# Attention with 16 heads: which of two score products gets paired PSUM banks, and how many heads one exp or one maximum covers

### Which function is being tuned?

```python
x = x + _L0_attn_b_ref(_layernorm(x, axis=-1), Wq, Wk, Wv)

def _L0_attn_b_ref(content, Wq, Wk, Wv):
    b, n, d = content.shape
    Q = (content @ Wq).reshape(b, n, HEADS, HEAD_DIM)
    K = (content @ Wk).reshape(b, n, HEADS, HEAD_DIM)
    V = (content @ Wv).reshape(b, n, HEADS, HEAD_DIM)
    scores = jnp.einsum('bqhd,bkhd->bhqk', Q, K) / math.sqrt(HEAD_DIM)
    alpha = jax.nn.softmax(scores, axis=-1)
    alpha = jnp.where(causal, alpha, 0)       # after the softmax
    return jnp.einsum('bhqk,bkhd->bqhd', alpha, V).reshape(b, n, d)
```

### Which lines change?

The two kinds of scores swap their buffers. Shifted scores get two pairs of banks: two matmuls (two heads) fill a pair, one exp reads both, and the semaphores count pairs. Query scores get two single banks: one matmul fills one, one maximum of 128x512 reads it, and the semaphores count single scores. The order of matmuls on TensorE stays the same.

```diff
--- before.py
+++ after.py
@@ -1602,8 +1602,8 @@
         oT = sb("oT", [P, T])
         rec = sb("rec", [P, 4, HG])
         on = sb("on", [P, 4, HG, HD])
-        qp = ps("qp", [P, 2, 2, T])
-        kp = ps("kp", [P, 2, T])
+        qp = ps("qp", [P, 2, T])
+        kp = ps("kp", [P, 2, 2, T])
         po = ps("po", [P, T])
         pn = ps("pn", [P, 4, P])
         id0, id_ready, v_zero, ones_made, krows_made = map(sem, ("id0", "id1", "vz", "one", "krow"))
@@ -1647,7 +1647,7 @@
         def _(sp):
             def load(j, r, n):
 
-                wait(sp, k_done, j * 16 - 48)
+                wait(sp, k_done, j * 8 - 24)
                 sp.sem_inc(passed, 1)
                 for x in (0, 1):
                     src = qk_parts[bass.ds(n, 1), x, r * HG:r * HG + HG].rearrange("o h r t -> r (o h) t")
@@ -1715,7 +1715,7 @@
 
             def split(j, e):
 
-                pool.wait_ge(mx_done, j * 8 + 8)
+                pool.wait_ge(mx_done, j * 16 + 16)
                 pool.sem_inc(passed, 1)
                 for s in (0, 1):
                     nc.gpsimd.tensor_copy(big[:, s], mx[:, e, s]).then_inc(part_done, 1)
@@ -1730,7 +1730,7 @@
                     split(i + 1, (g + 1) % 2)
                 for s in range(4):
                     kb = 3 - s
-                    pool.wait_ge(ex_done, i * 16 + 4 * s + 4)
+                    pool.wait_ge(ex_done, i * 8 + 2 * s + 2)
                     wait(pool, pv_done, i * 4 + s - 1)
                     pool.sem_inc(passed, 1)
                     nc.gpsimd.affine_select(out=low[:, s % 2], in_=al[:, s, :, kb * P:kb * P + P], compare_op=ALU.is_ge, fill=0.0,
@@ -1751,26 +1751,27 @@
 
                 if c == 0:
                     pe.wait_ge(qk_loaded[r], n * LOADS + LOADS)
-                wait(pe, mx_done, j * 8 + c - 1)
-                for s in (0, 1):
-                    h, qb = divmod(2 * c + s, 4)
-                    mm = nc.tensor.matmul(qp[:, c % 2, s], qk[0:R3, r, 0, h, qb * P:qb * P + P], qk[0:R3, r, 1, h, :], start=True, stop=True)
-                mm.then_inc(s_done, 1)
-
-            def shifted(i, r, n, s, h):
-
-                w, kb = 4 * s + h, 3 - s
+                wait(pe, mx_done, j * 16 + c - 1)
+                h, qb = divmod(c, 4)
+                nc.tensor.matmul(qp[:, c % 2], qk[0:R3, r, 0, h, qb * P:qb * P + P], qk[0:R3, r, 1, h, :],
+                                 start=True, stop=True).then_inc(s_done, 1)
+
+            def shifted(i, r, n, s, k):
+
+                w, kb = 2 * s + k, 3 - s
                 if w == 0:
                     pe.wait_ge(row_loaded[r], n * 16 + 16)
-                wait(pe, ex_done, i * 16 + w - 1)
-                nc.tensor.matmul(kp[:, w % 2], qk[0:R3 + 3, r, 1, h, kb * P:kb * P + P], qk[0:R3 + 3, r, 0, h, :],
-                                 start=True, stop=True).then_inc(k_done, 1)
+                wait(pe, ex_done, i * 8 + w - 1)
+                for h in (2 * k, 2 * k + 1):
+                    mm = nc.tensor.matmul(kp[:, k, h % 2], qk[0:R3 + 3, r, 1, h, kb * P:kb * P + P], qk[0:R3 + 3, r, 0, h, :],
+                                          start=True, stop=True)
+                mm.then_inc(k_done, 1)
 
             def values(i, r2, s):
 
                 kb = 3 - s
                 a, b = kb * P, kb * P + P
-                pe.wait_ge(ex_done, i * 16 + 4 * s + 4)
+                pe.wait_ge(ex_done, i * 8 + 2 * s + 2)
                 if s == 0:
                     wait(pe, o_put, i)
                     pe.wait_ge(v_done, i * 2 + 2)
@@ -1806,10 +1807,10 @@
                 first = isinstance(i, int) and i == 0
                 for s in range(4):
                     for k in (0, 1):
-                        for h in (2 * k, 2 * k + 1):
-                            shifted(i, g, n, s, h)
+                        shifted(i, g, n, s, k)
                         if ahead(i, 2):
-                            scores(i + 2, (g + 2) % G, n + (g + 2) // G, 2 * s + k)
+                            for c in (4 * s + 2 * k, 4 * s + 2 * k + 1):
+                                scores(i + 2, (g + 2) % G, n + (g + 2) // G, c)
                         if k == 0 and s > 0:
                             values(i, g % 2, s - 1)
                         elif k == 0 and not first:
@@ -1820,7 +1821,7 @@
                         turn_out(i - 1, i + 2 if ahead(i, 1) else NG)
 
             for j in (0, 1):
-                for c in range(8):
+                for c in range(16):
                     scores(j, j, 0, c)
             turn_max(0, 0)
             rows(pe, group)
@@ -1832,10 +1833,10 @@
             nc.vector.memset(qk[R3:R3 + 3, :, 1].rearrange("s r h q -> s r (h q)"), 1.0).then_inc(krows_made, 1)
 
             def maximum(j, e, c):
-                dve.wait_ge(s_done, j * 8 + c + 1)
+                dve.wait_ge(s_done, j * 16 + c + 1)
                 if c == 0:
                     wait(dve, mx_turned, j - 1)
-                nc.vector.tensor_reduce(mx[:, e, 0, 2 * c:2 * c + 2], qp[:, c % 2], AX_X, ALU.max, negate=True).then_inc(mx_done, 1)
+                nc.vector.tensor_reduce(mx[:, e, 0, c:c + 1], qp[:, c % 2], AX_X, ALU.max, negate=True).then_inc(mx_done, 1)
 
             def put_row(j, r, n):
                 dve.wait_ge(mx_turned, j + 1)
@@ -1856,19 +1857,19 @@
                 nc.vector.tensor_tensor(cols, cols, on[:].rearrange("p t h d -> p t (h d)"), ALU.add).then_inc(add_done, 1)
 
             def group(i, g, n, e):
-                for c in range(8):
+                for c in range(16):
                     if ahead(i, 2):
                         maximum(i + 2, g % 2, c)
-                    if c == 4 and not (isinstance(i, int) and i == 0):
+                    if c == 8 and not (isinstance(i, int) and i == 0):
                         if g == 1:
                             dve.wait_ge(x_loaded[e], n // 2 * 16 + 16)
                             dve.sem_inc(passed, 1)
                         normalise(i - 1, (g - 1) % G, e if g else 1 - e)
-                    if c == 2 and ahead(i, 1):
+                    if c == 4 and ahead(i, 1):
                         put_row(i + 1, (g + 1) % G, n + (g + 1) // G)
 
             for j in (0, 1):
-                for c in range(8):
+                for c in range(16):
                     maximum(j, j, c)
             put_row(0, 0, 0)
             rows(dve, group, pair=True)
@@ -1886,11 +1887,10 @@
             def group(i, g, n, e):
                 for s in range(4):
                     wait(act, pv_done, i * 4 + s - 3)
-                    for h in range(HG):
-                        w = 4 * s + h
-                        act.wait_ge(k_done, i * 16 + w + 1)
-                        nc.scalar.activation(al[:, s, h], kp[:, w % 2], ACT.Exp).then_inc(ex_done, 1)
-                        if w == 3 and not (isinstance(i, int) and i == 0):
+                    for k in (0, 1):
+                        act.wait_ge(k_done, i * 8 + 2 * s + k + 1)
+                        nc.scalar.activation(al[:, s, 2 * k:2 * k + 2], kp[:, k], ACT.Exp).then_inc(ex_done, 1)
+                        if s == 0 and k == 1 and not (isinstance(i, int) and i == 0):
                             put_out(i - 1)
 
             rows(act, group)
```

### What does the profiler show before the change?

The page is one execution under the profiler, slowest core; times in us unless marked ns, Lnnn a source line. Parts: engine busy times, 40 slices in busy tenths (PEclk is TensorE's granted clock), DMA queues, the critical chain, the costliest instruction groups (busy, mean ns, idle before and its releaser), DMA issues. The chain is left out here.

```text
span 8521.9 us, 154633 instructions
## 1 busy us (share of the span) xinstructions
PE 7335.1 (86%) x53608; PEld 3812.4 (45%) x53608; DVE 4561.6 (54%) x7512; ACT 3735.7 (44%) x5940; POOL 2963.3 (35%) x2952
## 2 busy tenths in 40 slices
PE   6777599999999999998846997889999999872799
PEld 3444244444444444444525664533333333341666
DVE  4666355555555555555644115667777777654311
ACT  3444344444444444444540123446666666543011
POOL 0000556665666666662100330022222222220133
PEclk9999799999999999999975999989999999986699
DMA  8677423322222332212520115633333333251111
GB/s 108 140 148 140 71 37 50 45 36 41 36 41 36 46 45 41 36 26 76 177 75 24 52 52 157 206 105 85 85 83 83 85 85 84 74 166 60 30 53 47
DMA packets 1263301, 653.21 MB, mean 77 GB/s; under 512 B 665302, under 2 KB 1244380, under 8 KB 1261404
## 3 DMA queue, kind: packets, MB, share of 16 engines
q1 hardware_dynamic: 1244508, 597.32, 31.9%
q0 software_dynamic: 18432, 50.36, 1.9%
HBM read 360.37 MB, written 285.54 MB: 76 GB/s over the span
## 5 line engine op out<-in xcount | busy, mean ns | idle before, releaser
L292 DVE TENSOR_TENSOR acc<-acc,state 128x1024 f32<-128x1024 f32 x1024 | 1262.0, 1232 | 1451.2 <-PE acc L222 1451.2
L307 ACT ACTIVATE state<-acc 128x1024 f32<-128x1024 f32 x1024 | 1048.0, 1023 | 1525.6 <-PE acc L246 1525.6
L1838 DVE TENSOR_REDUCE atmx<-atqp 128x2 f32<-128x1024 f32 x1024 | 1252.1, 1223 | 404.8 <-PE atqp L1757 350.8
L1892 ACT ACTIVATE atal<-atkp 128x512 f32<-128x512 f32 x2048 | 1114.3, 599 | 681.6 <-PE atkp L1766 680.2
L246 PE MATMUL acc<-dm,kr 64*128 64x256 f32 x8192 | 1204.8, 414 | 0.5 <-DVE dm L294 0.5
L192 POOL TENSOR_SCALAR kz<-kbuf,negq 128x512 f32<-128x512 f32 x256 | 647.8, 2530 | 1074.8 <-PE acc L246 1052.0
L246 PEld LDWEIGHTS acc<-dm,kr 64*128 64x128 f32 x8192 | 729.3, 192 | 491.9 <-issue 440.0
L236 PE MATMUL sq<-state,qz 128*32 128x256 f32 x8192 | 667.7, 399 | 161.6 <-issue 161.6
L198 POOL TENSOR_SCALAR kr<-krow,rowaq 128x512 f32<-128x512 f32 x512 | 791.7, 1596 | 0.0
L1736 POOL TENSOR_SCALAR_AFFINE_SELECT atlow<-atal 128x512 f32<-128x512 f32 x512 | 324.8, 634 | 1214.0 <-ACT atal L1892 1214.0
L1766 PE MATMUL atkp<-atqk 99*128 99x512 bf16 x2048 | 693.2, 388 | 53.6 <-DMA atqk<-atrow 3.9
(11 more groups left out here) (332 smaller groups left out, 10151.6 us busy)
## 6 DMA issues: line engine op xcount, KB each, us to landing
qk_dram<-prparts SPq DMA_DIRECT2D x384, 128.0 KB
atqk<-qk_dram SPq DMA_DIRECT2D x256, 192.0 KB, 3.0
atqk<-qk_dram SPq DMA_DIRECT2D x256, 128.0 KB, 2.9
v_rows_dram<-parts SPq DMA_DIRECT2D x32, 768.0 KB, 4.2
b_rows_dram<-parts SPq DMA_DIRECT2D x32, 768.0 KB, 6.7
rows<-v_rows_dram SPq DMA_DIRECT2D x64, 384.0 KB
rows<-b_rows_dram SPq DMA_DIRECT2D x128, 192.0 KB
xt<-in_L_attn_a_x_dram SPq DMA_DIRECT2D x32, 512.0 KB, 7.2
```

Source lines behind the costliest of these rows:

```text
L292: nc.vector.tensor_tensor(acc[:, u], acc[:, u], state[:, par, u], ALU.mult).then_inc(scaled_ready[u], 1)
L307: nc.scalar.activation(state[:, 1 - par, u], acc[:, u], ACT.Tanh).then_inc(state_ready[u], 1)
L1838: nc.vector.tensor_reduce(mx[:, e, 0, 2 * c:2 * c + 2], qp[:, c % 2], AX_X, ALU.max, negate=True).then_inc(mx_done, 1)
L1892: nc.scalar.activation(al[:, s, h], kp[:, w % 2], ACT.Exp).then_inc(ex_done, 1)
```

### What were the times without the change?

| | before |
|---|---|
| median of 3 runs | 8529.83 us (8525.99 to 8534.01) |
| profiled execution | 8523.57 us, span 8521.9 us |
| PE (TensorE) busy, whole span | 7335.1 us (86%) |
| DVE (VectorE) busy, whole span | 4561.6 us (54%) |
| ACT (ScalarE) busy, whole span | 3735.7 us (44%) |
| 6200 to 6400 us, inside the attention | PE 194.67, DVE 154.32, ACT 128.50, POOL 57.33 us of 200; granted clock 1.00 |

### What happened to the run time?

The kernel now needs 1.2% more time.

The changed kernel takes 8624.83 us (median of 4 runs, 8619.61 to 8642.84), against 8527.91 us of the kernel before in the same runs: a ratio of 1.0118, with a 95% interval of 1.0102 to 1.0134.

What follows compares the result with a forecast made beforehand. The prediction took TensorE's program order in the attention, a loop of 3.54 us per step, as the bound. Values starting 0.33 us later over 512 steps (169 us) plus 13 us for normalising gave 8710 us, range 8650 to 8775.

Steps and rivals of the forecast that it cites:

- the direction: Whole kernel: the change makes it slower, chance 0.91, against 0.06 for faster and 0.03 for the same.
- the wait for exps goes: Attention, half k = 0: the second shifted score no longer waits for two single exps of 0.54 us each.
- faster case: Attention: maxima overlap enough to leave the loop, the removed wait of nearly 0.5 us per step counts; about 8290 us, chance 0.06.
- ScalarE's saved work lies off the path: Attention: the change cuts ScalarE's work, but that work is not on the path; no time was counted for it.
- two maxima enter the loop: Attention, query scores of k = 0: with single banks the second must wait for both maxima of k = 1.
- The length of two maxima in series: Attention, VectorE: a maximum over 512 estimated at 0.70 us in sequence, so two end 2.29 us into the step.
- a start: Attention step: the first maximum could begin about 0.45 us after the query scores, which start at 0.44 us.
- a release and last score: Attention, behind the two maxima: 0.06 us for the release and 0.3 for the last score, values starting near 2.65.
- Normalising between two maxima: Attention, VectorE: 1.1 us of work between two maxima adds perhaps 0.1 us per group, 13 us.
- Two terms of the same sign: Attention: 0.70 us per maximum in series, and normalising at perhaps 0.1 us per group, 13 us; both add time.

### Why the direction held and the size missed

**Main cause.** The change exchanges one wait for a longer one. A step is a quarter of a group's work on TensorE, counted from the first shifted score behind the values; it opens with the half k = 1. Before, TensorE's step of 3.54 us ran through two exps of one head each: the shifted scores of half k = 0 waited for those of half k = 1 to be read out of two single banks. After, it runs through two maxima: the query scores of half k = 0 wait for those of half k = 1 to be read out of two single banks, and the values stand behind them in TensorE's order. Two exps took 1.08 us and began 0.43 us into the step; two maxima take 1.28 us (the second starts 0.60 us after the first and lasts 0.68) and begin at 0.86. Less work stands behind them on TensorE (one score, 0.32 us to the values, where a shifted score and two query scores stood before, 0.75 us), but that makes up for only a part: the values start 2.53 us into a step instead of 2.32. That is 0.21 us in each of the 504 steps that make query scores, 106 us, and the attention grew by 103.3. With one maximum per score but four banks for the query scores the kernel took 8528.93 us, 1.0006 times the kernel before; with two banks 8624.83, 1.0118 times. The banks that the query scores lost are the cause.

**That the wait for exps goes: right.** It was put at nearly 0.5 us a step. Before, the loads of the shifted scores waited 335.8 us for exps in 1700 us of the attention; in the changed kernel the trace puts none of their waits down to an exp. That this was a real gain, only covered, shows with maxima over 256 of the 512 keys: the kernel took 8427.33 us (one run), and two of the four steps of a group 3.21 us, below the 3.54 of before. That it would be worth nearly 0.5 us in every step, as the forecast's faster case of about 8290 us counted, is not shown: the other two steps stop at 3.59 us, where the values wait for ScalarE's copy of the outputs, and at 3.50, where TensorE turns the outputs, and with 384 keys they stopped at the same times.

**That ScalarE's saved work lies off the path: right.** With one exp per head put back in the changed kernel's banks it took 8625.29 us, no different from 8624.83. The Trainium skill (Perfetto Trace Analysis, Optimizing Scalar/DVE Operations) says that larger operations can improve throughput if the engine is saturated. ScalarE was not (1160.57 us busy in the 1860 us around the attention of the kernel before), and the runs agree.

**That two maxima enter the loop: right.** With maxima over 384 of the 512 keys, each 0.132 us shorter, the kernel took 8526.85 us (one run), and a step without copy or turn of the outputs fell by 0.27 us, which is two of them. VectorE's amount of work was not the cause: the same 2048 maxima cost nothing with four banks.

**The length of two maxima in series: wrong, and this is the step that failed.** The forecast took 0.70 us for each from start to start, so that the last score of half k = 0 would start 2.35 us into the step and the values 2.65. Measured: the first maximum starts at 0.86 (0.89 forecast), the second 0.60 us after the first, the last score is released at 2.21 and the values start at 2.53. Two maxima take 1.28 us where the sum had 1.40, and that is the 0.12 us too much per step; a start put 0.03 us too late and a release and last score put 0.03 us too short cancel. As the length of one row 0.70 was close (684 ns); as the distance to the next it was 0.10 too long. It was laid between an elementwise operation over 256 columns, 0.42 us, and a line of the timeline that merges two maxima over 1024 into 2.54 us, read as 1.27 us each in sequence. But those two were not back to back: the second began 1.32 us after the first, when its scores had come. The start of the attention, where maxima do follow each other, stood in the same trace of the kernel before:

```profile
5592.95 18.90 DVE L1838 TENSOR_REDUCE atmx<-atqp 128x2 f32<-128x1024 f32 x16
```

Sixteen in 18.90 us with a mean row of 1.22 are 1.18 us from start to start, less than one row: the next instruction begins before the row of the last one ends. The Trainium skill (Perfetto Trace Analysis, Optimizing Scalar/DVE Operations) says that the write-acknowledgement half of an instruction's profiled latency overlaps with the next instruction. The trace of the changed kernel agrees that rows overlap: rows of 684 ns, 0.60 us apart. With 1.18 in place of 1.27 the same interpolation would have given 0.67, so the line of before shows that there is an overlap, but not all of it.

**Normalising between two maxima, 13 us: wrong.** The forecast added 0.1 us a group for the 1.1 us of VectorE that divide by the softmax sums. The step behind this work is no longer than the others.

```profile
6407.76 0.25 DVE L1850 RECIPROCAL atrec<-atpn 128x16 f32<-128x16 f32 x1
...
6408.73 0.60 PE L1766 MATMUL atkp<-atqk 99*128 99x512 bf16 x2
...
6408.93 3.15 DVE L1839 TENSOR_REDUCE atmx<-atqp 128x1 f32<-128x512 f32 x5
...
6412.48 0.61 PE L1766 MATMUL atkp<-atqk 99*128 99x512 bf16 x2
```

In these lines of the changed kernel's timeline the maxima start again 0.20 us into the step, and the step still takes 3.75 us: the delay is used up in the time in which VectorE would have been idle ahead of the first maximum at 0.86.

**The range.** It went from 8650 to 8775 us around 8710; 8650 is 0.23 us a step, and so it left no room for maxima that overlap. Two terms of the same sign were too large by 0.12 us a step (61 us) and 13 us; together they make up most of the 85 us between the forecast and the result.

### What carries over to other kernels?

Which buffers are pairs of banks decides which reader stands in the loop: in an engine's fixed order, find for each pair of buffers the nearest two writes that share one, and lay the reader's time between them. A swap of buffers between two readers moves the wait; it gains only if the new reader's time fits between its writes, whatever either engine's busy share is. Take the rate of instructions that follow each other from a stretch where they do, from start to start, and not from the length of their rows or from a merged line with a gap in it.

### What did the runs show of the hardware?

Maxima over 512 float32 columns in PSUM have rows of 684 ns but start 0.60 us apart when their scores are there (three in 1.89 us); so the length of a row overstates what each further one of a series adds by 0.08 us.

Two query scores put among the values made that stretch of TensorE 1.90 us instead of the 1.66 us that the parts take in the changed kernel. The trace puts a wait in it down to a maximum, but the last one had ended 0.23 us before the load that it names; whether the change between the two kinds of matmul is the cause was not isolated.
